# An attention kernel whose first staged parts are split by the sign of the decay

## The edit

The early parts of the first batch are made as four pieces instead of three: MINUS queries, all early MINUS keys of the second half, then PLUS queries, then the keys of the first half (PLUS of blocks 0 and 1, MINUS of blocks 2 and 3). Each pair of pieces is stored and loaded for group 1 before the next. The queries' split in halves makes eight instructions of 512 columns out of four of 1024. Group 1 takes its blocks as 4, 5, 6, 7, 2, 3, 0, 1; its first four need no correction. Quad 12 now waits for four loads of the second pair. The projection of the second half of the first batch's queries stands at quad 10 instead of 5.

```diff
-FIRST_PIECES = ("early queries", "early keys 0", "early keys 1", "late keys", "late queries")
+FIRST_PIECES = ("early queries -", "early keys -", "early queries +", "early keys", "late keys", "late queries")
...
-    return 2 * b + (1 if which == 0 and b > 0 else 0)
+    return 2 * b + (1 if b > 0 else 0)
...
+SECOND_ORDER = (4, 5, 6, 7, 2, 3, 0, 1)
...
-    return unit, g, (ORDERS[unit % 2] if quad >= 2 * NB else FIRST_ORDER)[i]
+    return unit, g, (ORDERS[unit % 2] if quad >= 2 * NB else SECOND_ORDER if quad >= NB else FIRST_ORDER)[i]
...
-JOBS = [(FIRST_VALUES, "v", 0), (3, "v", 1), (5, "q", 1), (22, "n", 0)]
+JOBS = [(FIRST_VALUES, "v", 0), (3, "v", 1), (10, "q", 1), (22, "n", 0)]
...
+            def load_first_queries(g, v, count):
+                for i in range(2):
+                    heads = slice(32 * i + HD * g, 32 * i + HD * g + HD)
+                    q_rows = qp_dram[0].rearrange("(t p) r n -> p r t n", t=2)[heads, :, :, :]
+                    sp.dma_start(Qs[64 * i:64 * i + 64, g, :, 0, v, :],
+                                 q_rows.rearrange("d r t n -> (d r) t n")[:, :, v * CH:(v + 1) * CH]).then_inc(count, 16)
...
-            store_queries(0, "early queries", 0)
-            store_keys(0, "early keys 0", early_keys[0], 0)
-            sp.wait_ge(parts_out[1], 16 * STORED)
-            load_queries(0, 1, slice(0, 1), stage_in[1])
-            sp.wait_ge(parts_out[0], 16 * STORED)
-            load_keys(0, 1, early_keys[0], stage_in[1])
-            store_keys(0, "early keys 1", early_keys[1], KL)
-            sp.wait_ge(parts_out[0], 16 * STORED * 2)
-            load_keys(0, 1, early_keys[1], stage_more)
+            for k, v in enumerate((MINUS, PLUS)):
+                store_queries(0, ("early queries -", "early queries +")[k], 0, slice(v, v + 1))
+                store_keys(0, ("early keys -", "early keys")[k], early_keys[1 - k], k * KL)
+                sp.wait_ge(parts_out[1], 16 * STORED * (k + 1))
+                load_first_queries(1, v, (stage_in[1], stage_more)[k])
+                sp.wait_ge(parts_out[0], 16 * STORED * (k + 1))
+                load_keys(0, 1, early_keys[1 - k], (stage_in[1], stage_more)[k])
...
-            pool.wait_ge(decay_half, 16)
-            pool.wait_ge(k_sb, 1)
-            decayed_keys(PLUS, slice(0, 2 * P), 0)
-            decayed_keys(MINUS, slice(2 * P, CH), 2 * P)
             pool.wait_ge(q0_ready, 2)
-            split_queries_of_first_group()
-            split(0, CH, 0)
+            split_queries_of_first_group(MINUS)
             pool.wait_ge(decay_in, 16)
             pool.wait_ge(k_sb, 2)
             decayed_keys(MINUS, slice(CH, S), 0)
+            split(0, CH, 0)
+            split_queries_of_first_group(PLUS)
+            decayed_keys(PLUS, slice(0, 2 * P), 0)
+            decayed_keys(MINUS, slice(2 * P, CH), 2 * P)
             split(0, CH, CH)
...
-                    pe.wait_ge(stage_more, 16 * 2)
+                    pe.wait_ge(stage_more, 16 * STAGED)
```

More of the change, by code:

```diff
@@ L389, in store_keys, with store_queries @@
                                  .broadcast_to([P, rows.stop - rows.start, n])).then_inc(parts_out[0], 16)
-            def store_queries(b, piece, qh):
+            def store_queries(b, piece, qh, signs=slice(0, 2)):
                 sp.wait_ge(parts_ready, pieces_made(b, piece))
+                cols = slice(signs.start * CH, signs.stop * CH)
                 for j in range(STORED):
                     rows = slice(PARTS * j, min(PARTS * j + PARTS, PRODUCTS))
-                    sp.dma_start(qp_dram[b, :, rows, qh * S:(qh + 1) * S],
-                                 parts[:, 1, 0:rows.stop - rows.start, :]).then_inc(parts_out[1], 16)
+                    sp.dma_start(qp_dram[b, :, rows, qh * S + cols.start:qh * S + cols.stop],
+                                 parts[:, 1, 0:rows.stop - rows.start, cols]).then_inc(parts_out[1], 16)
             def load_keys(b, g, cols, count):
@@ L590, in split, with split_queries_of_first_group @@
                 pool.sem_inc(parts_ready, 1)
-            def split_queries_of_first_group():
-                r, q = sq[:, 1, :], Q0.rearrange("p v n -> p (v n)")
-                to = [parts[:, 1, k, :] for k in range(PARTS)]
+            def split_queries_of_first_group(v):
+                r, q = sq[:, 1, v * CH:(v + 1) * CH], Q0[:, v, :]
+                to = [parts[:, 1, k, v * CH:(v + 1) * CH] for k in range(PARTS)]
                 chain(nc.gpsimd.tensor_copy(to[0], q))
@@ L625, in late_queries @@
                 pool.wait_ge(q_sb, 2 * b + 2)
-                stored_before(b, 1, 1)
+                stored_before(b, 1, 2 if b == 0 else 1)
                 decayed_queries(1)
```

## What the kernel has to compute

```python
x = x + attn(layernorm(x)) ; x = x + ffn(layernorm(x))       # ffn: 128x128, inputs rounded to fp8
# attn
q = x @ Wq ; k = x @ Wk ; v = x @ Wv
latent_kv = (k + v) @ W_down_kv
k_rec = latent_kv @ W_up_k ; v_rec = latent_kv @ W_up_v
scores = einsum('bhqd,bhkd->bhqk', qh, kh) * scale
decay = exp(-0.0001 * abs(i - j))
scores = clip(scores) * decay
out = einsum('bhqk,bhkd->bhqd', softmax(scores), vh) @ Wo
```

## Where the time went without the edit

| what | value |
|---|---|
| time, median of 3 | 535.85 us (535.15 to 536.35) |
| profiled execution, its own time | 536.72 us |
| span of that execution | 534.9 us |
| busy PE / ACT | 491.2 us (92%) / 490.5 us (92%) |
| busy DVE / GpSimd | 281.7 us (53%) / 218.9 us (41%) |
| GpSimd has split all queries / first keys / second keys | 22.73 / 26.65 / 31.99 us |
| GpSimd starts / ends the late keys | 34.37 / 39.48 us, of which it waited 2.37 us for a store of keys before |
| ScalarE's exponentials: eight pairs of group 0 | start 15.25, end 36.84 us, each pair 1.94 to 1.97 us |
| ScalarE's exponentials 24 and on | fifteen in a row from 44.87 us in 13.86 us |
| first store of keys and its load: issued at | 26.73 and 34.32 us |
| second store of keys and the load behind it: issued at | 35.59 and 40.59 us |
| f32 projection of one half (L817), x16 | 9.0 us in 16 pieces of 643 ns, two a projection |
| busy PE / ACT in 26 to 30 us; in 34 to 38 us | 3.71 / 2.74 us; 1.79 / 2.39 us |

### Profiler output for the unedited kernel

How to read it: one execution, slowest core, us unless ns; L and a number is a source line. 1 busy time by engine, 2 the same in 40 slices (tenths; PEclk the granted TensorE clock), 3 DMA queues, 4 the chain that set the end, 5 groups by cost and what they waited for, 6 DMA issues and landing times.

```text
span 534.9 us, 9389 instructions
## 1 busy us (share of the span) xinstructions
PE 491.2 (92%) x3457; PEld 113.1 (21%) x3457; DVE 281.7 (53%) x641; ACT 490.5 (92%) x534; POOL 218.9 (41%) x281
## 2 busy tenths in 40 slices
PE   8778799999999999999999999999999999999961
PEld 3311111231121221231121212222112212122220
DVE  5523754454744555554654555554555545455646
ACT  3769799999999999999999999999999999999961
POOL 0878506974251218993251217994101121002110
PEclk9999999999999999999999999999999999999995
DMA  5388789736997100757987000757987000100000
GB/s 175 128 288 201 237 250 216 259 140 206 257 208 177 50 5 25 276 171 218 256 171 179 8 5 7 263 177 222 260 189 161 26 7 7 45 1 2 1 20 25
DMA packets 49107, 73.79 MB, mean 138 GB/s; under 512 B 6112, under 2 KB 26528, under 8 KB 49056
## 3 DMA queue, kind: packets, MB, share of 16 engines
q1 hardware_dynamic: 48240, 72.85, 49.3%
q10 hardware_dynamic: 816, 0.28, 0.2%
HBM read 35.40 MB, written 35.65 MB: 133 GB/s over the span
## 4 chain that ended last, share of the span: by engine, by line
PE 46%; ACT 29%; issue 8%; DVE 6%; POOL 4%; DMA 3%; SPq 3%; DVEq 0%; POOLq 0%; ACTq 0%
ACT probs L749 28%; PE ps L948 23%; PE ps L932 13%; DVE ps L1173 2%; DMA o_raw<-pv_out 2%; PE ps L850 1%; PE ps L845 1%; PE ps L813 1%; PE ps L788 1%; SPq L442 1%; DMA kp_dram<-parts 1%; PE ps L822 1%; PE ps L817 1%; SPq L445 1%; POOL sq L575 1%
## 5 line engine op out<-in xcount | busy, mean ns | idle before, releaser
L749 ACT ACTIVATE probs<-ps 128x1024 f32<-128x1024 f32 x512 | 479.9, 1064 | 18.3 <-DVE ps L1173 12.5
L948 PE MATMUL ps<-probs,V 128*9 128x512 f32 x2048 | 269.0, 597 | 4.0 <-DVE pv_out L1181 1.5
L1173 DVE TENSOR_TENSOR ps<-ps,consts 128x256 f32<-128x256 f32 (+1 forms) x256 | 144.0, 566 | 179.9 <-PE ps L932 173.1
L932 PE MATMUL ps<-Qs,Ks 64*128 64x512 bf16 x992 | 181.6, 386 | 18.9 <-ACT probs L749 8.3
L932 PEld LDWEIGHTS ps<-Qs,Ks 64*128 64x128 bf16 x992 | 43.8, 93 | 290.6 <-ACT probs L749 269.1
L948 PEld LDWEIGHTS ps<-probs,V 128*9 128x9 f32 x2048 | 31.3, 88 | 79.5 <-issue 58.0
L636 POOL TENSOR_TENSOR xs<-xs,magic 128x512 f32<-128x512 f32 x7 | 8.9, 1276 | 92.5 <-DVE magic L1234 92.5
L553 POOL TENSOR_SCALAR rs<-mv 128x4 f32<-128x4 f32 (+1 forms) x10 | 2.3, 230 | 82.9 <-DVEq L1355 82.3
L575 POOL TENSOR_TENSOR sq<-kT,decay 128x256 f32<-128x256 f32 (+2 forms) x13 | 16.3, 1251 | 47.0 <-DVE kT L1273 31.1
L1181 DVE COPY pv_out<-ps 105x512 f32<-105x512 f32 x31 | 21.4, 691 | 24.7 <-PE ps L948 24.7
L587 POOL TENSOR_TENSOR sq<-sq,parts 128x1024 f32<-128x1024 f32 (+1 forms) x16 | 29.4, 1836 | 1.3
(11 more groups left out here) (148 smaller groups left out, 286.3 us busy)
## 6 DMA issues: line engine op xcount, KB each, us to landing
Qs<-qp_dram SPq DMA_DIRECT2D x26, 512.0 KB, 9.3
qp_dram<-parts SPq DMA_DIRECT2D x16, 768.0 KB, 4.8
Ks<-kp_dram SPq DMA_DIRECT2D x26, 384.0 KB, 6.0
kp_dram<-parts SPq DMA_DIRECT2D x12, 384.0 KB, 3.8
kp_dram<-parts SPq DMA_DIRECT2D x6, 768.0 KB, 4.3
qp_dram<-parts SPq DMA_DIRECT2D x8, 512.0 KB, 6.0
Qs<-qp_dram SPq DMA_DIRECT2D x12, 256.0 KB, 8.4
X<-L_attn_x SPq DMA_DIRECT2D x10, 256.0 KB, 3.0
```

Of the source, the lines that this page charges most:

```text
L749: nc.scalar.activation(probs[:, quad % RING, 2 * jp:2 * jp + 2, :].rearrange("p j n -> p (j n)"), ps_all[:, bank * CH:(bank + 2) * CH], AC ...
L932: last = nc.tensor.matmul(bank, Ks[half, g, jp, key_cols(v, kc)], Qs[half, g, jp, qh, v, :], start=True, stop=True)
L948: last = nc.tensor.matmul(pv[32 * j:32 * j + VW, :], V[:, unit // 2 * NB + kc, HG * j + g, :], probs[:, quad % RING, j, :], start=i == 0, ...
L1173: nc.vector.tensor_tensor(own, own, factors, ALU.mult).then_inc(fixed, 1)
```

## Forecast, written ahead of the run

It took TensorE and ScalarE, both 92% busy from about 60 us on, as untouched by the change. Gains at group 1's start and the restart near 62 us, partly offsetting, made 535.85 less about 2.1: 533.7 us, range 531.6 to 535.8.

## Timing with the edit

New time over old: 0.9951, so close to no change.

| kernel | median | runs | ratio to the kernel before, 95% interval |
|---|---|---|---|
| before | 535.85 us (535.15 to 536.45) | 5 | |
| after | 532.89 us (531.66 to 536.16) | 5 | 0.9951 [0.9936, 0.9967] |

The change makes the kernel 2.96 us faster, 0.5%. Its runs spread over 4.5 us, those of before over 1.3 us.

The account below looks back on a forecast made before the run.

Parts of the forecast that it names:

- GpSimd ends the first pieces at 23.6 us, the keys land near 34.5, ScalarE starts group 1 near 36, 3 us earlier.: Start of group 1: first keys split by 23.6 us instead of 26.65, load landing near 34.5, ScalarE starting 3 us earlier.
- Group 0 ends about 1 us sooner without the projection.: End of group 0, TensorE's: about 1 us sooner without the projection's two pieces of 643 ns.
- Quad 12 comes just in time, 0 to 1 us lost.: Quad 12, in group 1: second pair lands at 42 to 43 us, just when ScalarE comes; 0 to 1 us may be lost.
- GpSimd's list ends 1 to 1.5 us earlier, and the restart near 60 us is tied to it.: ScalarE's restart at 62.04 us: tied to GpSimd's list, which ends 1 to 1.5 us earlier; only that gained if all stays tied.
- 2 to 3.5 us: Restart near 60 us: the gain if one of two small VectorE instructions gets ahead of GpSimd's list.
- The change acts at two places in the first 62 us and touches nothing later.: Whole kernel: effects only at group 1's start and the restart before 62.04 us; nothing touched from about 60 us on.
- the sum of 2.1 us: Whole kernel: the total predicted gain, about 2.1 us off 535.85 us.
- The range: Whole kernel: predicted time between 531.6 and 535.8 us around 533.7 us.

## Afterwards

### Why the prediction was right, and where it was not

A quad is one block of 128 keys against 512 queries for four heads, two exponentials of ScalarE; group 1 starts with quad 8, the first that needs keys which GpSimd has split and which were stored and loaded. The lead is by how much the same exponential starts earlier than in the kernel before.

The main cause of the gain is that group 1 starts 2.6 us earlier. GpSimd ends the keys that quad 8 needs at 23.87 instead of 26.65 us, their load is issued at 28.57 instead of 34.32 us, and ScalarE doesn't stand for 2.16 us at quad 8. VectorE held ScalarE at two later places, behind small steps beside GpSimd's long instructions and behind the last gather of unit 0; with both taken out of either kernel the change was worth 2.45 us (532.75 against 530.30 us). With the pieces and order alone, the projection left at quad 5, the kernel took 533.87 us against 535.85 before.

- *GpSimd ends the first pieces at 23.6 us, the keys land near 34.5, ScalarE starts group 1 near 36, 3 us earlier.* Right in mechanism: 23.87 us, and 36.4 us, 2.6 us earlier. The shift of 3.0 us from 38.0 would have put the keys' landing at 35.0, not 34.5; they landed near 32 us, as their store landed sooner; what group 1 then waited for was the end of group 0.
- *Group 0 ends about 1 us sooner without the projection.* Nearly: group 0's exponentials took 0.8 us less (the stand of 1.18 us before the seventh pair became 0.46), but they began 0.3 us later, and ended 0.4 us sooner. This can be worth something only if the keys are there: with the move alone quad 8 still began at 38.4 us, and the kernel took 536.74 us, 0.9 us more than before. With the projection put back into the changed kernel the lead at the 58th exponential was as large as with it moved.
- *Quad 12 comes just in time, 0 to 1 us lost.* Right: the stands of ScalarE there are 0.2 us each (up to 0.8 us in the other traces with the new pieces).
- *GpSimd's list ends 1 to 1.5 us earlier, and the restart near 60 us is tied to it.* The list ended 1.36 us earlier. The tie is real: with the small steps moved to where GpSimd is idle, they took 0.28 and 0.15 instead of 1.98 and 1.86 us. But two of three small steps got ahead of GpSimd's long instructions, not one (the third of them by falling into a pause of 0.18 us), and the whole stand shrank from 3.31 to 0.73 us, so the lead rose to 5.1 us and, with the stand of 0.74 us behind it gone too, to 5.9 us. "2 to 3.5 us" was too small for this step: it counted an earlier restart, and left out what came behind it, 0.74 us of standing and a granted clock of 0.83 in 60 to 70 us, which after was 1.00.
- *The change acts at two places in the first 62 us and touches nothing later.* This step failed. There was a third place. (The 92% from which it argued are shares of the whole span; from 120 to 400 us before, ScalarE was busy for 99%.) A lead of 5.9 us at 77 us brought VectorE to the sums of unit 0 (the first half of the first batch) well before their last gather had landed: VectorE waited 1.63 us there instead of 0.46, ScalarE stood 2.23 us behind it, and 1.05 us more under a TensorE clock of 0.50. 3.4 us of the lead went between the 58th and the 96th exponential. With the inversion one quad later the kernel took 531.35 us.

So the sum of 2.1 us came out near the measured 2.96 by luck, with two errors that offset each other: a lead of 5.9 us where 2.1 were summed, 3.8 us too little, and 3.4 us of loss not seen. The range held, but not for the reason given. The part of the lead that comes from the small steps brought nothing when it was made alone: with only these steps moved in the kernel before, it took 535.91 us against 535.85.

Why a larger lead buys less is read from the traces. The bulk loads of the first batch's second half follow GpSimd's list: their first was issued at 72.51 us before and 70.92 after, 1.6 us earlier. The next batch's keys and unit 0's gathers follow the compute, 5.9 and 7.6 us earlier. The queue's timeline after has

```profile
87.44 2.00 SPq L390 DMA_DIRECT2D kp_dram<-parts  x3
...
94.27 0.63 SPq L456 DMA_DIRECT2D o_raw<-pv_out  x1
```

and before

```profile
93.34 2.01 SPq L388 DMA_DIRECT2D kp_dram<-parts  x3
...
101.88 0.63 SPq L445 DMA_DIRECT2D o_raw<-pv_out  x1
```

The DMA engines were free at part of 92 to 96 us before (share 0.58) when the keys' store came, and full from 74 to 94 us after, and the store's first parts took 7.4 us to land instead of 4.3, its last 9.1 instead of 6.0. It landed at about 97.5 us; the gather, issued at 94.27 while it was under way, landed 1.6 us later, 4.84 us after its issue. Before, the store had landed when the gather was issued, and that gather took 1.97 us. That this queueing is what delayed the gather is argued from these rows; no run changed the transfers alone. That lead is lost at the wait for the gather is shown: with the inversion one quad later the changed kernel took 531.35 us instead of 532.89. In the kernel before, moving the small steps alone gave a lead of 4.7 us and no time in the median (535.91 us), and moving the inversion as well gave 532.75 (the steps then stood three quads earlier too, out of the way of GpSimd's next work). Why the loss differs from execution to execution stays open in part: with the small steps moved alone, the slowest three of ten executions (537.3 to 537.8 us) had a mean granted clock of 0.979 or 0.980 and the fastest three (534.1 to 534.5) 0.988 or 0.989, but the changed kernel's fastest execution (531.66 us) had 0.982.

### What to carry to other kernels

A gain early in a kernel is a lead, and each transfer or list that another clock drives can take it back: line the two traces up by counting the instructions of the engine that sets the pace (here ScalarE's exponentials), and the place of the loss shows. Before more is spent on the start, move the first in-order wait that the lead will run into, here an inversion that had a quad to spare. Put small VectorE steps where GpSimd is idle, or ahead of its long instructions.

### What the runs showed of the hardware

- A VectorE product of one column, 0.15 us long, took 1.86 us beside a GpSimd instruction of 1.89 us and ended with it; a cast of 128x128 took 1.53 instead of 0.20.
- Taking such a stand of 3.31 us away changed the kernel's time by nothing (ratio 1.0008 [0.9989, 1.0026]) until a wait 40 us further on was moved too (532.75 us).
- A gather of 16 KB landed after 4.84 us when a store issued before it on the same queue landed only 3.2 us after the gather's issue, and after 1.97 us when it was issued behind a landed store (DMA share 0.09 in the 2 us before its issue).
- TensorE, busy for 1.81 of 4 us, was then granted a clock of 0.50 for 2 us (104 to 106 us after the change). In another kernel it was busy for 1.53 of 4 us and the clock stayed at 1.00.
